# One decoder layer on eight cores: new instruction orders for all engines, and products that begin before the low part is ready

## Chip, cores and metric

The kernel runs on all eight cores of one Trainium2 chip. Each core gets four of the 32 sequences and all weights; the cores don't exchange anything. The time is device microseconds of the slowest core. Engines: PE is TensorE, DVE is VectorE, ACT is ScalarE, POOL is GpSimd, SP issues the DMAs.

## What is computed

```python
x = x + self_attention(layernorm(x))        # 16 heads; A = softmax(scores[n,e,a,b], axis=a); Out[n,e,a] = sum_b A[n,e,a,b] * V[n,e,a]
x = x + cross_attention(layernorm(x), ctx)  # 16 heads, band mask |i - j| <= 64, softmax over keys
x = x + moe(layernorm(x))                   # router softmax over 8 experts, top 2, renormalized, plus a bias of the probabilities
```

Tensors are 32 x 128 x 256 float32. The reshape in the self-attention is `Q.reshape(N, heads, L, dh)` without a transpose, so a head is a block of eight tokens, and the output of a token is its value times a weight (a sum of softmax terms); queries and keys must be laid out anew before scores can be formed.

## The kernel before

A core has four sequences in two pairs, g = 0 and g = 1; a tile holds 128 tokens of both sequences of a pair (128 x 512 with 256 channels each). Each engine runs a straight list of calls, written out at the end of its block: SP from line 376, POOL from 482, ACT from 667, DVE from 1051, PE from 1424. An engine works through its list in order, so a call whose wait is not yet met holds all calls behind it. The lists of the two pairs are interleaved: while one pair is in its self-attention, the other has its projections, and so on. Semaphores carry the data dependencies.

PSUM has eight banks. `BANK_USERS` (line 38) names, in PE's order, which result sits in which bank; `freed_before` (line 290) makes a producer wait until the bank's former user has been read. Changing PE's order thus needs a new table.

Projections of the self-attention, of the context and of the experts are computed as three products: an fp32 value is split into a high part, rounded to fp32r, and a low part, the remainder. `PRODUCTS` lists (weight part, activation part), and each entry is two matmuls (two blocks of 128 channels), so a result takes six. For activations PE turns them (`turn_h1`, `turn_c`, `turn_h3`), ACT writes the high part (`high`, line 533, semaphore `rounded`), and then DVE the low part (`low`, line 801, semaphore `emptied`). Before, a projection waits for `emptied`.

The steps for a pair g, in order of data:

- DVE `statistics1`, POOL `invert_deviation(1, g)` (variance to the power -1/2, line 477), DVE `normalize1`, PE `turn_h1`, ACT and DVE the two parts.
- PE `project_k1`, `project_q1` (two halves each), `project_v1`. ACT and DVE copy the halves of keys and queries out, SP lays them anew by DMA (`lay`, line 355: four DMAs each) after waiting for both halves, ACT or DVE orders the keys.
- PE `self_scores(g, j)` for j of 0 to 3 (16 small matmuls of 16 rows, for the units 2j and 2j + 1), DVE `self_max`, ACT `self_exps(g, u)` for u of 0 to 7 (four exponentials each), DVE `self_invert`, PE `self_weights(g, u)`. A unit's exponentials need the weights of the unit four before (`e1` has four slots).
- DVE `copy_w`, PE `turn_w`, DVE `place_w`, PE `spread_w`, DVE `weigh_v`, PE `project_o1`, DVE `add_x1` and `statistics2`, POOL `invert_deviation(2, g)`, DVE `normalize2`, PE `turn_h2`, ACT `copy_h2`, PE `project_q2`.
- Cross-attention in the same manner: `cross_scores`, `cross_max` (DVE, with the mask), `cross_exps` (ACT), `cross_turn` (PE), `copy_turned` (ACT or DVE), `cross_attend`, `divide_o2`, `project_o2`, `add_x2`, `statistics3`, `normalize3`, `turn_h3`.
- PE `route`, DVE the choice of two experts (`route_share` to `route_weights`), PE `run_experts(g, f)` for f of 0 to 7 (six matmuls of 512 columns each), and their weighted sum by DVE (`sum_experts`) or by ACT and POOL (`scale_experts`, `add_experts`).

SP's list matters here: it lays keys and queries of pair 0, loads the rest of the weights, then lays keys and queries of pair 1, and only then issues `load_context(1)`, the expert weights (`load_experts`, line 349; from the fifth on each waits for a low split) and the router. SP's list does not change. POOL splits each of the eight blocks of expert weights into a high and a low part (`split_experts_high`, line 443, and `split_experts_low`, line 448), and its list has the powers of the layer norms among these.

The context's turned tile has one buffer for both pairs: `high_c(1)` on ACT waits until `project_k2(0)` and `project_v2(0)` are done.

## Time and profile before

| | us |
|---|---|
| runs shown | 125.23, 125.28, 123.94 |
| the profiled execution | 123.94 |
| its span, slowest core (core 0) | 122.1 |
| spans of the other cores | 117.5 to 122.0 |
| PE busy | 103.6 (85%) |
| DVE busy | 87.0 (71%) |
| ACT busy | 74.5 (61%) |
| POOL busy | 43.4 (36%) |

Times in the rows are microseconds from the first instruction of a core. A row of a timeline merges neighbours of one kind (x4 is four of them) and has, in brackets, how long the engine stood idle before and what ended that. PEclk is the granted clock of TensorE as a share of 2.4 GHz. A busy PE is not PE at its peak, since matmuls are pipelined and the clock has two levels.

### The profile page before, as it was taken

What the parts mean: (1) busy time and instruction counts of PE and PEld (TensorE: products, weight loads), DVE (VectorE), ACT (ScalarE), POOL (GpSimd) and SP (SyncE); (2) the same over time, 40 slices, a digit from 0 to 9 for tenths busy, and PEclk for the clock granted to TensorE, in tenths of its full rate; (3) what the DMA queues carried; (4) which work ended last, traced back from release to release, by engine and by line L of the source; (5) the groups of instructions that cost most, each with busy time, mean ns of one, the idle gap of its engine ahead of it and who ended that gap; (6) DMA issues with size and microseconds to landing.
All of it is one profiled execution on the core that took longest, in us unless ns stands there. A gap on an engine that the chain in (4) does not pass through costs nothing.

```text
span 122.1 us, 2769 instructions; the slowest of 8 cores (117.5 to 122.1 us)
## 1 busy us (share of the span) xinstructions
PE 103.6 (85%) x858; PEld 80.9 (66%) x858; DVE 87.0 (71%) x329; ACT 74.5 (61%) x319; POOL 43.4 (36%) x63
## 2 busy tenths in 40 slices
PE   5847998999999993198796999978999996699990
PEld 2227987898878772175575677857877883677860
DVE  6685954557788690793999977988569889278632
ACT  4054575964999697041899999987975521402220
POOL 7902300071020999899405000020000645403640
PEclk9999999558999999959999999999999999959999
DMA  3884149852568434200000000000000000110002
GB/s 95 171 263 160 43 103 106 154 159 50 64 161 234 195 97 160 86 0 3 0 5 3 0 0 0 5 0 3 0 8 0 3 0 0 43 43 0 5 0 86
DMA packets 6574, 7.66 MB, mean 63 GB/s; under 512 B 928, under 2 KB 4512, under 8 KB 6560
## 3 DMA queue, kind: packets, MB, share of 16 engines
q1 hardware_dynamic: 6560, 7.49, 23.9%
q8 instruction: 7, 0.11, 0.4%
q14 instruction: 7, 0.06, 0.2%
HBM read 5.91 MB, written 0.52 MB: 53 GB/s over the span
## 4 chain that ended last, share of the span: by engine, by line
PE 48%; DVE 16%; DMA 12%; POOL 9%; issue 5%; SPq 5%; ACT 3%; DVEq 0%; ACTq 0%
PE bank L1419 16%; PE bank L1240 9%; DMA expert_raw<-experts 6%; DMA c_in<-ctx 6%; DVE bank L949 4%; POOL w_experts L450 4%; PE bank L1192 4%; PE bank L1334 4%; POOL w_experts L445 3%; PE bank L1308 3%; PE bank L1389 3%; PE bank L1365 3%; PE bank L1405 2%; DVE nmax L949 2%; SPq L361 2%
## 5 line engine op out<-in xcount | busy, mean ns | idle before, releaser
L1419 PE MATMUL bank<-w_experts,turned_h 128*128 128x512 f32 x96 | 25.2, 418 | 0.0
L604 ACT ACTIVATE e<-bank,nmax 128x128 f32<-128x128 f32 x64 | 22.5, 415 | 3.9 <-PE bank L1348 2.7
L620 ACT ACTIVATE e<-bank,nmax 128x128 f32<-128x128 f32 x64 | 22.5, 386 | 3.2 <-DVE nmax L949 3.2
L1419 PEld LDWEIGHTS bank<-w_experts,turned_h 128*128 128x128 f32 x96 | 18.8, 200 | 4.2 <-issue 0.2
L465 POOL TENSOR_TENSOR y<-y,scaled 128x256 f32<-128x256 f32 x14 | 10.3, 733 | 24.9 <-ACT scaled L657 18.0
L949 DVE CUSTOM_DVE_ANT_0 bank<-bank,mask 128x128 f32<-128x128 f32 x64 | 16.4, 324 | 2.6 <-PE bank L1365 2.6
L604 ACT ACTIVATION_READ_ACCUMULATOR e<-bank,nmax 128x1 f32 x64 | 16.3, 256 | 0.0
L620 ACT ACTIVATION_READ_ACCUMULATOR e<-bank,nmax 128x1 f32 x64 | 14.5, 226 | 0.0
L878 DVE TENSOR_REDUCE nmax<-bank 128x4 f32<-128x512 f32 x16 | 10.5, 679 | 4.1 <-PE bank L1334 4.1
L480 POOL TENSOR_TENSOR rstd<-rstd,minus_half 128x2 f32<-128x2 f32 x6 | 4.2, 700 | 24.7 <-DVE rstd L773 24.6
L657 ACT ACTIVATE scaled<-bank,r_c 128x256 f32<-128x256 f32 x14 | 5.8, 474 | 10.6 <-PE bank L1419 10.6
L445 POOL TENSOR_TENSOR w_experts<-expert_raw,one 128x512 fp32r<-128x512 f32 x8 | 8.3, 1039 | 11.0 <-DMA expert_raw<-experts 11.0
L1047 DVE SCALAR_TENSOR_TENSOR y<-bank,r_c,y 128x256 f32<-128x256 f32 x18 | 8.7, 483 | 3.7 <-PE bank L1419 3.0
L1192 PE MATMUL bank<-ident,h 128*128 128x128 f32 x24 | 3.9, 284 | 7.8 <-DVE h L779 7.7
L450 POOL TENSOR_TENSOR w_experts<-expert_raw,w_experts 128x512 fp32r<-128x512 f32 x8 | 10.1, 1272 | 0.2
L1334 PE MATMUL bank<-laid_queries,keys_by_head 16*128 16x128 f32 x128 | 9.6, 301 | 0.5 <-ACT keys_by_head L568 0.5
L1334 PEld LDWEIGHTS bank<-laid_queries,keys_by_head 16*128 16x128 f32 x128 | 8.2, 203 | 1.8 <-issue 0.8
L1192 PEld LDWEIGHTS bank<-ident,h 128*128 128x128 f32 x24 | 2.5, 140 | 9.9 <-DVE h L779 7.5
L949 DVE DVE_READ_ACCUMULATOR2_ANT nmax<- 128x1 f32 x64 | 9.0, 140 | 0.0
L1374 PE MATMUL bank<-ident,e 128*128 128x128 f32 x64 | 8.6, 277 | 0.3 <-ACT e L620 0.2
L1374 PEld LDWEIGHTS bank<-ident,e 128*128 128x128 f32 x64 | 7.1, 141 | 2.2 <-ACT e L620 1.2
L631 ACT ACTIVATE e_t<-bank 128x512 f32<-128x512 f32 x10 | 6.0, 622 | 1.2 <-PE bank L1374 1.2
(127 smaller groups left out, 195.7 us busy)
## 6 DMA issues: line engine op xcount, KB each, us to landing
expert_raw<-experts SPq DMA_DIRECT2D x8, 256.0 KB, 3.5
e<-w_split SPq DMA_DIRECT2D x3, 256.0 KB, 5.9
x_in<-x SPq DMA_DIRECT2D x2, 256.0 KB, 4.0
c_in<-ctx SPq DMA_DIRECT2D x2, 256.0 KB, 5.7
e_t<-w_split SPq DMA_DIRECT2D x1, 512.0 KB, 7.5
laid_keys<-keys SPq DMA_DIRECT2D x8, 64.0 KB, 2.7
laid_queries<-queries SPq DMA_DIRECT2D x8, 64.0 KB, 2.6
w_o<-w_out SPq DMA_DIRECT2D x1, 512.0 KB, 7.1
```

The lines of the kernel that those rows point to most:

```text
L445: nc.gpsimd.tensor_tensor(WE[:, 0, k], expert_raw[:, k % STAGED], one[:].to_broadcast([P, CHUNK]), ALU.mult)\
L450: nc.gpsimd.tensor_tensor(WE[:, 1, k], expert_raw[:, k % STAGED], WE[:, 0, k], ALU.subtract)\
L465: nc.gpsimd.tensor_tensor(y[g][:, b, :], y[g][:, b, :], scaled[:, n % SCALED, :], ALU.add).then_inc(added[b], 1)
L604: last = nc.scalar.activation(e1[:, n % SLOTS, k, :], held(f"s{u}", g)[:, k * P:(k + 1) * P], ACT.Exp, bias=nmax1[g][:, u, k:k + 1], scale ...
L620: last = nc.scalar.activation(e2[:, n % SLOTS, k, :], held(f"c{u}", g)[:, k * P:(k + 1) * P], ACT.Exp, bias=nmax2[g][:, u, k:k + 1], scale ...
L878: nc.vector.tensor_reduce(nmax1[g][:, u, :], held(f"s{u}", g).rearrange("p (s a) -> p s a", a=P), AX.X, ALU.max, negate=True).then_inc(sel ...
L949: last = nc.vector.tensor_tensor_reduce(scores, scores, mask[:], 1.0, MASKED, ALU.add, ALU.min, nmax2[g][:, u, s:s + 1])
L1192: last = nc.tensor.transpose(held(name, g)[:, k * P:(k + 1) * P], source[:, b, c * P:(c + 1) * P], ident[:])
L1240: last = nc.tensor.matmul(to, W[name][:, wp, c, m * P:(m + 1) * P], turned[:, xp, c, :], start=(k == 0 and c == 0), stop=(k == 2 and c == ...
L1334: last = nc.tensor.matmul(held(f"s{2 * j + b}", g)[:, k * P:(k + 1) * P], keys_by_head[row:row + HD, e % 8].rearrange("r c t -> r (c t)"), ...
L1374: last = nc.tensor.transpose(held(f"t{u}", g)[:, k * P:(k + 1) * P], e2[:, n % SLOTS, k, :], ident[:])
L1419: last = nc.tensor.matmul(held(f"f{f}", g), turned_h3[g][:, xp, c, b * TOK:(b + 1) * TOK], WE[:, wp, c * EX // 2 + f // PAIR, :], start=(k ...
```

## The change

All four lists of calls (POOL, ACT, DVE, PE) get a new order, and with PE's order the table of banks is new; SP's list stays. The order of the three products becomes high x high, low weight x high activation, high weight x low activation, and where `low` is given (keys and queries of the self-attention, and the router) PE waits for the high part first and for the low part only ahead of the third product. A function for an idle matmul, `keep_warm`, is defined and not called. Nothing else is added or removed: the counts of all other instructions stay.

Cut are the table of banks, the cross-attention's parts of the lists of ACT (`copy_turned` of units 2 and 6 of pair 0 and of 2 and 7 of pair 1 come to ACT, those of unit 4 of pair 0 and of 0, 4, 5 and 6 of pair 1 go to DVE, and `router_exps(0)` goes ahead of `cross_exps(1, 6)`) and DVE (`copy_q2_second(1)` goes behind `divide_o2(0)`, `cross_max(1, 4)` ahead of `normalize3(0)`, `router_max(0)` ahead of `cross_max(1, 7)`).

```diff
--- before.py
+++ after.py
...
@@ -492,21 +492,21 @@
             residual1(0)
             residual1(1)
             split_experts_high(0)
+            split_experts_low(0)
             split_experts_high(1)
-            split_experts_low(0)
+            split_experts_low(1)
             split_experts_high(2)
-            split_experts_low(1)
             split_experts_low(2)
             split_experts_high(3)
             split_experts_low(3)
             split_experts_high(4)
+            split_experts_low(4)
             invert_deviation(2, 0)
-            split_experts_low(4)
-            residual2(0)
             split_experts_high(5)
-            split_experts_low(5)
             split_experts_high(6)
             split_experts_high(7)
+            residual2(0)
+            split_experts_low(5)
             split_experts_low(6)
             split_experts_low(7)
             invert_deviation(2, 1)
@@ -670,18 +670,17 @@
             high_c(0)
             copy_k1_first(0)
             split_high("v1")
+            copy_q1_first(0)
             split_high("k2")
-            copy_q1_first(0)
+            high_h1(1)
             split_high("v2")
             add_v1(0)
-            high_h1(1)
             order_keys(0)
-            copy_k2_even(0)
+            copy_q1_first(1)
             copy_k1_first(1)
             self_exps(0, 0)
             self_exps(0, 1)
             self_exps(0, 2)
-            copy_q1_first(1)
             self_exps(0, 3)
             self_exps(0, 4)
             self_exps(0, 5)
@@ -689,11 +688,12 @@
             self_exps(0, 7)
             self_exps(1, 0)
             self_exps(1, 1)
+            self_exps(1, 2)
             high_c(1)
-            self_exps(1, 2)
             self_exps(1, 3)
             self_exps(1, 4)
             self_exps(1, 5)
+            copy_k2_even(0)
             self_exps(1, 6)
             self_exps(1, 7)
             copy_h2(0)
...
@@ -1049,71 +1048,71 @@
                         in1=y[g][:, b, :], op0=ALU.mult, op1=ALU.add).then_inc(added[b], 1)
 
             make_warm()
-            make_spreads()
             make_halves()
             statistics1(0)
             normalize1(0)
             split_low("k1")
+            low_h1(0)
+            statistics1(1)
             scale_biases()
+            split_low("q1")
+            copy_k1_second(0)
+            normalize1(1)
+            split_low("v1")
+            copy_q1_second(0)
+            split_low("k2")
+            low_h1(1)
+            split_low("v2")
             make_even_bias()
-            low_h1(0)
-            split_low("q1")
-            statistics1(1)
-            copy_k1_second(0)
-            split_low("v1")
-            split_low("k2")
-            copy_q1_second(0)
-            normalize1(1)
             low_c(0)
-            split_low("v2")
-            low_h1(1)
+            copy_q1_second(1)
+            make_spreads()
             self_max(0, 0)
             self_max(0, 1)
+            copy_k1_second(1)
+            self_invert(0, 0)
             self_max(0, 2)
-            copy_k1_second(1)
             self_max(0, 3)
             self_max(0, 4)
+            self_invert(0, 1)
             self_max(0, 5)
-            self_invert(0, 0)
-            self_invert(0, 1)
-            copy_q1_second(1)
             self_invert(0, 2)
-            copy_k2_odd(0)
+            self_max(0, 6)
+            self_max(0, 7)
+            order_keys(1)
+            self_invert(0, 3)
             add_v2(0)
-            self_invert(0, 3)
-            self_max(0, 6)
-            order_keys(1)
-            self_max(0, 7)
             add_v1(1)
             self_invert(0, 4)
+            self_max(1, 0)
+            self_max(1, 1)
             self_invert(0, 5)
             self_invert(0, 6)
-            self_max(1, 0)
+            self_max(1, 2)
             self_invert(0, 7)
-            self_max(1, 1)
+            self_max(1, 3)
             copy_w(0)
-            self_max(1, 2)
+            self_max(1, 4)
             place_w(0)
-            self_max(1, 3)
-            self_max(1, 4)
-            weigh_v(0)
-            low_c(1)
+            self_max(1, 5)
+            split_router()
             self_invert(1, 0)
             self_invert(1, 1)
             self_invert(1, 2)
-            self_max(1, 5)
+            weigh_v(0)
+            low_c(1)
+            self_invert(1, 3)
             add_x1(0)
             statistics2(0)
-            self_invert(1, 3)
             self_max(1, 6)
             self_max(1, 7)
             self_invert(1, 4)
             self_invert(1, 5)
             normalize2(0)
+            self_invert(1, 6)
             add_v2(1)
-            self_invert(1, 6)
             self_invert(1, 7)
-            split_router()
+            copy_k2_odd(0)
             copy_w(1)
             copy_k2_odd(1)
             place_w(1)
...
@@ -1182,7 +1182,7 @@
             sum_experts(1, 7)
         @block.tensor
         def _(pe):
-            PRODUCTS = ((0, 0), (0, 1), (1, 0))
+            PRODUCTS = ((0, 0), (1, 0), (0, 1))
 
...
+            def keep_warm(name, g):
+
+                wait(pe, *freed_before(name, g))
+                nc.tensor.matmul(held(name, g)[:, TOK2:2 * TOK2], ident[:], warm_in[:, 0:TOK2], start=True, stop=True)
+
...
-            def project_rows(name, g, turned, m, to):
+            def low_part(k, name, g):
+
+                if k == 2:
+                    pe.wait_ge(emptied[name], g + 1)
+
+            def project_rows(name, g, turned, m, to, low=None):
 
 
                 for k, (wp, xp) in enumerate(PRODUCTS):
+                    if low:
+                        low_part(k, low, g)
                     for c in range(C):
                         last = nc.tensor.matmul(to, W[name][:, wp, c, m * P:(m + 1) * P],
                                                 turned[:, xp, c, :],
@@ -1245,10 +1257,10 @@
             def project_half(name, m, g, turned):
 
                 pe.wait_ge(w_low[name], 1)
-                pe.wait_ge(emptied["turn_h1"], g + 1)
+                pe.wait_ge(rounded["turn_h1"], g + 1)
                 bank_name = name + "ab"[m]
                 wait(pe, *freed_before(bank_name, g))
-                project_rows(name, g, turned, m, held(bank_name, g)[:, 0:TOK2]).then_inc(filled[bank_name], 1)
+                project_rows(name, g, turned, m, held(bank_name, g)[:, 0:TOK2], low="turn_h1").then_inc(filled[bank_name], 1)
 
@@ -1397,10 +1409,11 @@
             def route(g):
                 if g == 0:
                     pe.wait_ge(router_ready, 2)
-                pe.wait_ge(emptied["turn_h3"], g + 1)
+                pe.wait_ge(rounded["turn_h3"], g + 1)
                 wait(pe, *freed_before("logits", g))
                 for b in range(PAIR):
                     for k, (wp, xp) in enumerate(PRODUCTS):
+                        low_part(k, "turn_h3", g)
                         for c in range(C):
...
@@ -1431,44 +1444,44 @@
             project_k1(0, 1)
             project_q1(0, 0)
             project_q1(0, 1)
+            turn_h1(1)
             project_v1(0)
-            turn_h1(1)
-            project_k2(0)
+            project_q1(1, 0)
+            project_q1(1, 1)
             project_k1(1, 0)
             self_scores(0, 0)
+            project_k1(1, 1)
             self_scores(0, 1)
-            project_k1(1, 1)
             self_scores(0, 2)
-            project_q1(1, 0)
-            project_q1(1, 1)
+            self_weights(0, 0)
+            self_scores(0, 3)
             project_v2(0)
-            self_weights(0, 0)
             self_weights(0, 1)
             self_weights(0, 2)
-            self_scores(0, 3)
+            project_v1(1)
             self_weights(0, 3)
-            project_v1(1)
             self_scores(1, 0)
+            self_weights(0, 4)
             self_scores(1, 1)
-            self_weights(0, 4)
+            self_scores(1, 2)
             self_weights(0, 5)
             self_weights(0, 6)
             self_weights(0, 7)
             turn_c(1)
             turn_w(0)
-            self_scores(1, 2)
+            project_k2(0)
             spread_w(0)
-            self_scores(1, 3)
-            project_o1(0)
             self_weights(1, 0)
             self_weights(1, 1)
+            self_weights(1, 2)
+            project_o1(0)
+            self_weights(1, 3)
+            self_scores(1, 3)
             project_k2(1)
-            self_weights(1, 2)
-            self_weights(1, 3)
             project_v2(1)
             self_weights(1, 4)
+            self_weights(1, 5)
             turn_h2(0)
-            self_weights(1, 5)
             self_weights(1, 6)
             self_weights(1, 7)
             project_q2(0, 0)
@@ -1479,53 +1492,53 @@
             project_q2(0, 1)
             project_o1(1)
             cross_turn(0, 0)
+            cross_turn(0, 1)
             cross_scores(0, 2)
+            cross_attend(0, 0)
+            cross_turn(0, 2)
             cross_scores(0, 3)
-            cross_turn(0, 1)
-            cross_turn(0, 2)
+            turn_h2(1)
             cross_turn(0, 3)
-            turn_h2(1)
-            cross_attend(0, 0)
+            cross_turn(0, 4)
             project_q2(1, 0)
+            cross_attend(0, 1)
+            cross_turn(0, 5)
+            cross_scores(1, 0)
+            cross_turn(0, 6)
+            cross_scores(1, 1)
+            cross_turn(0, 7)
+            cross_attend(0, 2)
+            turn_r(0)
+            cross_attend(0, 3)
             project_q2(1, 1)
-            cross_attend(0, 1)
-            cross_scores(1, 0)
-            cross_turn(0, 4)
-            cross_turn(0, 5)
-            cross_turn(0, 6)
-            cross_turn(0, 7)
-            turn_r(0)
-            cross_attend(0, 2)
-            cross_attend(0, 3)
-            cross_scores(1, 1)
             project_o2(0)
             cross_turn(1, 0)
             cross_turn(1, 1)
-            cross_turn(1, 2)
             cross_scores(1, 2)
             cross_scores(1, 3)
+            cross_turn(1, 2)
             cross_turn(1, 3)
             turn_h3(0)
             cross_attend(1, 0)
             cross_attend(1, 1)
             route(0)
+            cross_turn(1, 4)
             run_experts(0, 0)
-            cross_turn(1, 4)
-            cross_turn(1, 5)
             run_experts(0, 1)
             run_experts(0, 2)
-            cross_attend(1, 2)
+            cross_turn(1, 5)
             cross_turn(1, 6)
             cross_turn(1, 7)
-            run_experts(0, 3)
+            cross_attend(1, 2)
             turn_r(1)
             cross_attend(1, 3)
+            run_experts(0, 3)
+            project_o2(1)
             run_experts(0, 4)
-            project_o2(1)
             run_experts(0, 5)
             run_experts(0, 6)
+            turn_h3(1)
             run_experts(0, 7)
-            turn_h3(1)
             route(1)
             run_experts(1, 0)
             run_experts(1, 1)
```

## Rows read from the trace of the kernel before

**Rows 1.** Cores view: span and mean granted TensorE clock of two cores.

```profile
core 0: 122.1 us, clock 0.944
...
core 4: 117.6 us, clock 0.956
```

**Rows 2.** Timeline of SP's DMA issues, 10 to 53 us: start, us, engine, line, out<-in.

```profile
15.56 2.47 SPq L361 DMA_DIRECT2D laid_queries<-queries  x4
...
23.09 2.48 SPq L361 DMA_DIRECT2D laid_keys<-keys  x4
...
27.95 2.48 SPq L361 DMA_DIRECT2D laid_queries<-queries  x4
...
31.85 2.00 SPq L352 DMA_DIRECT2D expert_raw<-experts  x2
```

**Rows 3.** Timeline of POOL, 31 to 53 us; in brackets idle before, and releaser.

```profile
35.78 1.04 POOL L445 TENSOR_TENSOR w_experts<-expert_raw,one 128x512 fp32r<-128x512 f32 x1 [7.94 <-DMA expert_raw<-experts]
...
39.86 1.04 POOL L445 TENSOR_TENSOR w_experts<-expert_raw,one 128x512 fp32r<-128x512 f32 x1 [3.04 <-DMA expert_raw<-experts]
...
48.91 0.70 POOL L480 TENSOR_TENSOR rstd<-rstd,minus_half 128x2 f32<-128x2 f32 x1
```

**Rows 4.** Timeline of DVE, first 58 us.

```profile
2.14 1.40 DVE L923 COPY spread_group<-group_of_row 128x256 f32<-128x256 f32 x1
...
20.00 1.89 DVE L878 TENSOR_REDUCE nmax<-bank 128x4 f32<-128x512 f32 x3 [2.72 <-PE bank L1334]
...
49.72 1.59 DVE L779 TENSOR_SCALAR h<-x,moments,rstd 128x256 f32<-128x256 f32 x2 [3.91 <-POOL rstd L480]
...
52.74 0.96 DVE L756 TENSOR_TENSOR router_t<-router_raw,router_t 128x16 fp32r<-128x16 f32 x1
...
57.37 0.30 DVE L949 CUSTOM_DVE_ANT_0 bank<-bank,mask 128x128 f32<-128x128 f32 x1 [1.29 <-PE bank L1365]
```

**Rows 5.** Timeline of DVE in core 4, from 52 us: its first cross maximum.

```profile
52.77 0.30 DVE L949 CUSTOM_DVE_ANT_0 bank<-bank,mask 128x128 f32<-128x128 f32 x1 [1.39 <-PE bank L1365]
```

**Rows 6.** Timeline of PE, first 21 us.

```profile
10.07 0.63 PE L1192 MATMUL bank<-ident,c_in 128*128 128x128 f32 x4 [1.46 <-DMA c_in<-ctx]
...
13.48 1.66 PE L1240 MATMUL bank<-turned_h,w_v 128*128 128x256 f32 x12
...
18.80 2.29 PE L1334 MATMUL bank<-laid_queries,keys_by_head 16*128 16x128 f32 x32 [0.47 <-ACT keys_by_head L568]
```

**Rows 7.** Groups of instructions: busy us, mean ns, idle before and releasers.

```profile
L604 ACT ACTIVATE e<-bank,nmax 128x128 f32<-128x128 f32 x64 | 22.5, 415 | 3.9 <-PE bank L1348 2.7 <-DVE nmax L878 1.2
...
L1348 PE MATMUL bank<-e,rsum 128*32 128x128 f32 x128 | 5.9, 303 | 0.2
...
L1297 PE MATMUL bank<-w_o,turned_o 128*128 128x256 f32 x16 | 4.0, 392 | 0.9 <-DVE turned_o L912 0.9
```

**Rows 8.** Tile view of e: durations min/median/max ns, first and last start us.

```profile
L604 ACT ACTIVATE e<-bank,nmax x64: 358/411/527, 20.8 to 47.6; 128x128 f32<-128x128 f32 x64
```

**Rows 9.** Stretches, core 5: us, busy by engine, PEclk, DMA share, GB/s.

```profile
21.00:31.00 10.00, 10.00 (x59) 9.10 (x60) 5.32 (x13) 6.17 (x33) 2.52 (x2) 0.50 0.60 127
```

**Rows 10.** Timeline of PE, 95.5 to 122 us.

```profile
96.12 1.89 PE L1319 MATMUL bank<-w_o,o 128*128 128x256 f32 x8
...
102.69 0.66 PE L1192 MATMUL bank<-ident,h 128*128 128x128 f32 x4 [0.55 <-DVE h L779]
...
104.76 1.50 PE L1405 MATMUL bank<-router_t,turned_h 128*128 128x8 f32 x12 [1.41 <-DVE turned_h L803]
...
106.12 12.79 PE L1419 MATMUL bank<-w_experts,turned_h 128*128 128x512 f32 x48
```

**Rows 11.** Stretches, core 0, columns as in the group of core 5.

```profile
80.00:84.00 4.00, 3.05 (x56) 1.98 (x48) 3.31 (x16) 3.31 (x14) 0.70 (x1) 1.00 0.00 0
...
106.30:110.00 3.70, 3.70 (x10) 2.88 (x10) 2.57 (x15) 0.61 (x4) 0.00 (x0) 0.55 0.10 35
...
114.00:119.00 5.00, 4.90 (x22) 3.74 (x20) 2.00 (x5) 1.18 (x3) 2.94 (x4) 1.00 0.01 3
```

36 lines of the change are left out of this document (18 added, 18 removed), and 40 rows, old and new, of the table BANK_USERS.

## Prediction

> **What bounds the kernel now.** I read the span first, then the queues in the order of their waits, then the stages by granted clock. The profiled run took 123.94 us, 1.84 us more than the 122.1 us span of its slowest core, core 0 [rows 1]; sums below are made against it. The two other runs shown were 125.23 and 125.28 us, so the median lies 1.3 us above my base; I add about half of that at the end.
>
> Four stages follow one another: self-attention (to 57.4 us), cross-attention (to about 82), the first pair's experts among the rest of the cross-attention (to 106.3), the second pair's experts (to 119). In the first, a long chain leaves the compute engines: the second pair's keys and queries must be laid out by DMA before SP may issue the context and the expert weights. SP begins to lay keys at 23.09, waits for the queries until 27.95, and issues the first experts at 31.85 [rows 2]. POOL gets the first at 35.78 and the second at 39.86, and from there splits experts without a pause; the power `invert_deviation(2, 0)` stands behind them and runs at 48.91 [rows 3]. VectorE waits 3.91 us for it before normalize2(0) at 49.72 [rows 4], and TensorE and ScalarE stand still behind that. The first cross maximum runs at 57.37 [rows 4].
>
> That this start sets the end is seen in another core of the same run: core 4 has its first cross maximum at 52.77 [rows 5] and spans 117.6 us [rows 1], so 64.8 us follow in it and 64.7 in core 0. What the first stage gains arrives at the end, as long as the rest is not made longer.
>
> **The change part by part.**
>
> *Start, and the order of products.* The count of matmuls stays. Products with the high part of the activations now go first and only the last two of six wait for the low part. For the first keys this buys nothing: they stand behind turn_c(0), which waited for the context's DMA until 10.07 [rows 6]. Moving make_spreads from VectorE's head buys nothing for the same reason; where it stands now, VectorE idled 2.72 us for scores ahead of its first maximum, and that hides it. Without that cover it would cost its longest instruction at least, 1.40 us, and about 1.8 in all [rows 4]. `keep_warm` is defined and never called: zero.
>
> *Queries and keys of the second pair.* Turn_h1(1) goes ahead of v1(0) and k2(0) goes far back. V1's twelve matmuls take 1.66 us from 13.48 [rows 6]; with the turn (0.63) before them they end near 15.9. The two query halves and the first key half, six matmuls or half of that each, then end near 18.5. The first scores can't start earlier than 18.80, since the first queries are laid from 15.56 [rows 2] and landed then. One score group takes half of 2.29 [rows 6], the other key half 0.85; with hand-overs 20.9. VectorE copies it behind make_spreads and two maxima: 22.0, against 23.09. The queries are long done, so SP goes on without its wait: 22.0 + 2.5 + 2.5 + 1.4 (context) gives experts at 28.4, 3.4 us sooner [rows 2]. Bounds: 2.4 us (core 4 issued 2.45 sooner than core 0 and won 4.6 us at the first cross maximum), and 4.0 if DMAs are issued at the shortest of their rows.
>
> *POOL's order.* Each low split now follows its high split. The power has five lows ahead instead of four, but the first low (1.27 us) falls into the wait between 36.82 and 39.86 [rows 3]; from the second expert on, four highs and four lows remain as before. So it costs nothing, and with experts 3.4 us sooner the power starts at 45.5 and ends at 46.2. Normalize2(0) took 1.59 us [rows 4]; I take 1.5: 47.7. Residual2(0) goes back past three splits; its user, add_x2(0), comes some 25 us later.
>
> *TensorE after the first pair.* K2(0) now stands between turn_w(0) and spread_w(0), and scores(1, 3) behind o1(0). Call X the end of the first pair's last exponential. From X TensorE has: one unit's weights 0.4, turn_c 0.65, turn_w 0.3, k2 1.7 as v1's, spread 1.0 (half of o1's matmuls), three units' weights 1.1, o1 2.0, weights 0.4, scores 1.15, k2 and v2 1.7 each, two weights 0.8 [rows 6, 7]: 12.9 us to turn_h2(0). From the end of normalize2(0) to the first cross maximum were 6.06 us [rows 4]; I take off 1.0 (q2's half ran at half clock after the long idle) and 0.5 (a unit's weights now go earlier): 4.5. So the first cross maximum comes at the later of 47.7 + 4.5 = 52.2 and X + 17.4.
>
> *X.* First exponential near 20.9; 64 exponentials ran from 20.8 to 47.6 with 3.9 us of waits [rows 7, 8], 0.363 from one to the next: 32 take 11.6, X = 32.5 without waits. But every core ran part of this stage at 1.2 GHz: granted 0.50 for the ten microseconds from 21 in core 5 [rows 9]. There unit 5's exponential waits for the weights of unit 1, which now stand behind v2(0): 2.8 us for v2 at half clock, some 4 us of waits in all, X = 36.0 and the cross maximum at 53.4. Bounds 49.9 to 53.4, with 52.2 from POOL beside them. As the slowest of eight cores counts, I take 53.2: 4.2 us gained. The router split (0.96 us its second instruction, behind POOL [rows 4]) moves from 52 us to about 36; there it stands ahead of the inversions that release weights and exponentials, and has some 1.4 us before TensorE, still on k2 and spread, asks for them; I cost it at nothing, and at 1 us if its own DMA is late.
>
> *Cross-attention.* The sixteen maxima, their copies and exponentials stay; ScalarE gives one of ten copies of turned exponentials to VectorE (0.6 us). Walking the new lists with the old durations gives o2(1) between 0.5 us sooner and 0.6 later, relative to the first cross maximum. I take zero and keep plus or minus 1.
>
> *The last turn.* Run_experts(0, 4) goes behind o2(1), and turn_h3(1) ahead of run_experts(0, 7). Before, TensorE stood 0.55 us ahead of the turn and 1.41 us between turn and route [rows 10]; now expert work of about 1.5 us covers the second gap. The turn waits for normalize3(1), 4.7 us after o2(1) ended [rows 10]; three expert units of 1.4 us fill most of that. From o2(1) to the second pair's experts I count 8.0 us (4.7, turn 0.7, a unit 1.4, route 1.3), against 8.1: zero within error. The clock is the larger item. After those gaps 106.3 to 110 ran at a granted 0.55 (ten matmuls in 3.7 us), while 114 to 119 ran at 1.00 with 22 in 4.9, 0.223 each [rows 11]. At that, 48 take 10.7 us, against 12.79 [rows 10], which overlaps the route by 0.2: 1.9 us if it holds. Bounds 0 (the clock falls, or VectorE's sums can't follow) and 1.9. For 1.9 speaks the stretch from 80 to 84, with transposes and idle time (3.05 of 4 us busy), at 1.00 [rows 11]; I take it.
>
> The Trainium skill speaks against that last step: TensorE: Matmul & The Clock Gate, Part 4: PE-mode transpose, states that transposes do not count as busy for the gate as other matmuls do. By that, the turn ahead of the last experts would not keep the clock, and the sum would lack the 1.9 us. The stretch from 80 to 84, many transposes at full clock, doesn't bear it out but doesn't refute it.
>
> Sum: 123.94 - 4.2 + 0 - 1.9 = 117.8; with half the distance to the median, 118.4 us.
>
> **Rivals.** *The clock falls again* in the last stage, because the turn, the route of 8-column matmuls and any wait for normalize3(1) are too light: 118.4 + 1.9 = 120.3. For it: it did so before, in core 0 [rows 11]; against: most of the gap is filled. Chance 0.22.
>
> *The experts don't come sooner*, as their DMAs or POOL are held by something else: the second took 4 us longer than the first [rows 3]. Then the power stays near 48.9 and only the 1.0 + 0.5 after it remain, some in doubt: first cross maximum one to two us sooner, 121 to 122. Chance 0.13.
>
> *It does not do what it says*: both fail, within 1% of before. Chance 0.08.
>
> *Slower.* One mechanism: weights of units 1 and 3 stand behind v2(0) and v1(1), so a slow TensorE stops ScalarE, and X grows. X + 17.4 passes 57.37 when X passes 40.0; to be 1% slower with the last stage unchanged X must pass 41.2, nine microseconds of waits in 32 exponentials. Before, all 64 waited 3.9 us [rows 7]; it decides only if half clock holds for far more than the ten microseconds of core 5, about 127 us then. Chance 0.05.
>
> **How the numbers follow.** The forecast has 0.52. Its own range is 116.4 to 119.6: X and the DMA bounds give about 1 us each way, the cross stage another. With the clock's fall (0.22) and most of the late experts (0.13) the range goes from 116.4 to 122.8. A difference of 1% is about what a measurement of this kernel can tell from none. Faster by over 1%: 0.52 + 0.22 + 0.13 = 0.87; within 1%: 0.08; slower: 0.05.
>
> **What would show it.** Right: SP issues the first experts near 28.4; POOL's power starts at 45 to 46; VectorE waits for it under 2 us; first cross maximum at 52 to 53.5 in core 0's like; no idle over 0.5 us between turn_h3(1) and route(1); granted 1.00 through the last 48 matmuls. Wrong: ScalarE waiting over 4 us for weights in the first pair, a gap of over 1 us ahead of turn_h3(1) with 0.5 granted after it, or more than 66 us from first cross maximum to end.

## The result and the profile after

The changed kernel takes 118.26 us, the median of 13 runs (116.08 to 120.29); the kernel before, in the same comparison, 124.95 us (123.43 to 126.6, 14 runs). The ratio is 0.9393, 95% interval 0.9325 to 0.9462; like every ratio below, it is over the fast runs alone (four of the 13 here), while the medians are over all runs, and so it is a little under the quotient of the medians, 0.946. The forecast was 118.4 us, so the total was met. Not all of its terms were.

The profiled execution took 117.98 us. Both profiles were cut at the same four events in each of the eight cores, and the times averaged over the cores:

| stretch, mean over eight cores | before | after | change | forecast |
|---|---|---|---|---|
| start to first cross maximum | 55.1 | 53.2 | -1.9 | -4.2 |
| first cross maximum to the end of o2(1) | 40.65 | 38.95 | -1.7 | 0 +- 1 |
| end of o2(1) to the second pair's first expert matmul | 8.4 | 7.5 | -0.9 | 0 |
| the last 48 expert matmuls | 12.9 | 11.2 | -1.7 | -1.9 |

The sum, -6.2 us, is also the change of the mean span: 120.3 to 114.1 us. In core 0, the slowest in both profiles, for which the forecast was made, the four changes are 2.1, 1.7, 0.6 and 1.6 us.

The first row is the least certain. Two experiments below (e1, e2) have the same first stage as the changed kernel and show 54.4 and 54.2 us; two others (e3, e7) have the old one and show 55.5 and 55.2. Over all these profiles the stage gained 1.5 us (55.3 against 53.8), and a difference of 1 us between two single profiles at this event is not shown.

First the timeline of SP's issues, core 0 of the changed kernel, which answers to [rows 2]:

```profile
22.20 2.50 SPq L361 DMA_DIRECT2D laid_keys<-keys  x4
24.88 3.23 SPq L361 DMA_DIRECT2D laid_queries<-queries  x4
...
28.84 0.94 SPq L352 DMA_DIRECT2D expert_raw<-experts  x2
```

The experts were issued at 28.84 (forecast 28.4), and SP's wait ahead of the queries is gone. Next the timeline of VectorE in core 0, against [rows 4], and of POOL, against [rows 3]:

```profile
30.40 0.69 DVE L834 COPY keys_by_head<-laid_keys 128x1024 f32<-128x1024 f32 x1 [3.49 <-DMA laid_keys<-keys]
...
47.61 0.17 DVE L772 TENSOR_SCALAR rstd<-moments 128x2 f32<-128x2 f32 x1
...
55.28 0.30 DVE L948 CUSTOM_DVE_ANT_0 bank<-bank,mask 128x128 f32<-128x128 f32 x1 [0.90 <-PE bank L1377]
```

```profile
47.86 0.70 POOL L480 TENSOR_TENSOR rstd<-rstd,minus_half 128x2 f32<-128x2 f32 x1 [2.40 <-DVE rstd L772]
```

In core 0 a wait has changed hands. Before, VectorE waited 3.91 us for POOL's power [rows 4]; now POOL stands 2.40 us for VectorE's statistics. Cores 3, 4 and 5 show the same with 1.85, 0.46 and 1.26 us; in the other four POOL still does not wait, and its power is what comes late. And VectorE has a new wait, 3.49 us, for the second pair's laid keys. What follows from it on TensorE stands in its timeline, core 0 and then core 3 of the same run, with two rows of ScalarE from each core for X, the end of the first pair's last exponential:

```profile
31.24 0.66 PE L1360 MATMUL bank<-e,rsum 128*32 128x128 f32 x8 [2.85 <-DVE rsum L886]
...
34.42 3.10 PE L1346 MATMUL bank<-laid_queries,keys_by_head 16*128 16x128 f32 x32
...
50.82 0.66 PE L1192 MATMUL bank<-ident,h 128*128 128x128 f32 x4
```

```profile
33.64 1.72 PE L1346 MATMUL bank<-laid_queries,keys_by_head 16*128 16x128 f32 x32
...
47.14 0.66 PE L1192 MATMUL bank<-ident,h 128*128 128x128 f32 x4
```

```profile
33.06 0.37 ACT L604 ACTIVATE e<-bank,nmax 128x128 f32<-128x128 f32 x1
33.31 0.21 ACT L604 ACTIVATION_READ_ACCUMULATOR e<-bank,nmax 128x1 f32 x1
```

```profile
33.44 0.37 ACT L604 ACTIVATE e<-bank,nmax 128x128 f32<-128x128 f32 x1
33.69 0.21 ACT L604 ACTIVATION_READ_ACCUMULATOR e<-bank,nmax 128x1 f32 x1
```

X is 33.4 in core 0 and 33.8 in core 3. From X to turn_h2(0) core 3 needs 13.3 us (forecast 12.9), core 0 17.4. The stretches show why; columns as in [rows 9], the granted clock is third from the end; first core 0, then core 3:

```profile
21.00:31.00 10.00, 7.26 (x99) 6.08 (x97) 5.66 (x13) 9.77 (x56) 2.54 (x2) 0.98 0.87 169
31.00:41.00 10.00, 9.76 (x98) 8.10 (x99) 6.11 (x18) 5.88 (x34) 7.12 (x7) 0.50 0.81 215
...
101.69:107.00 5.31, 5.31 (x25) 4.41 (x25) 3.84 (x24) 0.98 (x5) 1.01 (x2) 1.00 0.07 25
107.00:113.00 6.00, 5.86 (x26) 4.50 (x24) 4.24 (x11) 2.14 (x6) 4.42 (x6) 1.00 0.01 3
```

```profile
21.00:31.00 10.00, 10.00 (x85) 8.53 (x84) 5.76 (x14) 8.34 (x49) 3.02 (x3) 0.50 0.83 196
31.00:41.00 10.00, 9.96 (x145) 8.18 (x144) 8.09 (x22) 9.22 (x51) 9.67 (x9) 0.99 0.61 184
```

Both run ten microseconds at 1.2 GHz. Core 3 does so ahead of X, where ScalarE's exponentials set most of the pace: from the first exponential to X it takes 13.4 us, core 0 12.2, and core 2, where ScalarE never waits in between, 11.2. So 1 to 2 us of the half clock show. Core 0 does so mostly after X, where TensorE is the chain, and the same two groups of scores take 3.10 us instead of 1.72. First cross maximum: 51.6 in core 3, 55.28 in core 0.

Core 2 is as late as core 0, with 55.32 us, but by another way. Its clock was 1.00 from 31 to 41 us. There POOL, still splitting experts, ran the power late, TensorE stood 3.27 us for what hangs on it, and ran the stretch behind turn_h2(0) at 1.2 GHz. POOL, TensorE, the stretch and VectorE in core 2:

```profile
46.53 0.71 POOL L480 TENSOR_TENSOR rstd<-rstd,minus_half 128x2 f32<-128x2 f32 x1
```

```profile
49.49 0.86 PE L1192 MATMUL bank<-ident,h 128*128 128x128 f32 x4 [3.27 <-DVE h L778]
```

```profile
49.80:53.20 3.40, 3.40 (x25) 2.14 (x22) 2.61 (x8) 1.51 (x3) 3.40 (x4) 0.50 0.00 0
```

```profile
55.32 0.30 DVE L948 CUSTOM_DVE_ANT_0 bank<-bank,mask 128x128 f32<-128x128 f32 x1 [1.39 <-PE bank L1377]
```

From turn_h2(0) to the first cross maximum core 2 needs 5.83 us, each of the other seven 4.46. The last two rows of core 0's stretches (1.00 to the end) answer to [rows 11]. Last the end of TensorE's timeline in core 0, against [rows 10]:

```profile
92.33 1.89 PE L1331 MATMUL bank<-w_o,o 128*128 128x256 f32 x8
93.86 4.46 PE L1432 MATMUL bank<-w_experts,turned_h 128*128 128x512 f32 x18
98.56 0.66 PE L1192 MATMUL bank<-ident,h 128*128 128x128 f32 x4 [0.23 <-DVE h L778]
98.97 1.63 PE L1432 MATMUL bank<-w_experts,turned_h 128*128 128x512 f32 x6
100.44 1.40 PE L1418 MATMUL bank<-router_t,turned_h 128*128 128x8 f32 x12
101.69 11.17 PE L1432 MATMUL bank<-w_experts,turned_h 128*128 128x512 f32 x48
```

The gap of 1.41 us between turn and route is gone, 0.23 us are left ahead of the turn, and the last 48 take 11.17 us, in all eight cores.

### The profile page after: what moved, and what is told of

Same layout as the page of the kernel before. It is cut to its first block, busy times and chain, and to the rows that moved or that the text cites. A ratio compares the mean times of both kernels' runs of the same rounds, so it can differ in the third digit from the quotient of the medians.

```text
span 116.2 us, 2769 instructions; the slowest of 8 cores (112.4 to 116.2 us)
## 1 busy us (share of the span) xinstructions
PE 102.7 (88%) x858; PEld 79.5 (68%) x858; DVE 84.9 (73%) x330; ACT 74.2 (64%) x318; POOL 43.1 (37%) x63
## 4 chain that ended last, share of the span: by engine, by line
PE 58%; DMA 14%; DVE 13%; issue 6%; SPq 4%; ACT 3%; DVEq 0%; ACTq 0%
PE bank L1432 16%; DMA laid_keys<-keys 8%; DMA c_in<-ctx 6%; PE bank L1386 6%; PE bank L1346 5%; PE bank L1377 5%; PE bank L1192 4%; PE bank L1401 4%; PE bank L1360 3%; PE bank L1309 3%; PE bank L1331 3%; PE bank L1252 3%; DVE h L778 3%; PE bank L1320 3%; PE bank L1418 2%
## 5 line engine op out<-in xcount | busy, mean ns | idle before, releaser
L1432 PE MATMUL bank<-w_experts,turned_h 128*128 128x512 f32 x96 | 23.3, 396 | 0.0
L1432 PEld LDWEIGHTS bank<-w_experts,turned_h 128*128 128x128 f32 x96 | 17.7, 188 | 3.7 <-issue 0.2
L604 ACT ACTIVATION_READ_ACCUMULATOR e<-bank,nmax 128x1 f32 x64 | 15.8, 249 | 0.0
L620 ACT ACTIVATION_READ_ACCUMULATOR e<-bank,nmax 128x1 f32 x64 | 15.8, 247 | 0.0
L1346 PE MATMUL bank<-laid_queries,keys_by_head 16*128 16x128 f32 x128 | 10.4, 340 | 0.8 <-ACT keys_by_head L568 0.8
L1346 PEld LDWEIGHTS bank<-laid_queries,keys_by_head 16*128 16x128 f32 x128 | 9.1, 237 | 2.3 <-issue 1.2
L1386 PE MATMUL bank<-ident,e 128*128 128x128 f32 x64 | 9.4, 279 | 0.3 <-ACT e L620 0.3
L1360 PE MATMUL bank<-e,rsum 128*32 128x128 f32 x128 | 6.5, 324 | 3.0 <-DVE rsum L886 2.8
L1210 PE MATMUL bank<-r_wide 128*128 128x512 f32 x8 | 6.5, 963 | 1.5 <-DVE r_wide L939 1.5
L454 POOL TENSOR_TENSOR x_in<-x_in,brow 128x512 f32<-128x512 f32 x2 | 2.5, 1292 | 13.6 <-DMA brow<-bias_row 13.6
```

Of the source, the lines that this page charges most:

```text
L604: last = nc.scalar.activation(e1[:, n % SLOTS, k, :], held(f"s{u}", g)[:, k * P:(k + 1) * P], ACT.Exp, bias=nmax1[g][:, u, k:k + 1], scale ...
L620: last = nc.scalar.activation(e2[:, n % SLOTS, k, :], held(f"c{u}", g)[:, k * P:(k + 1) * P], ACT.Exp, bias=nmax2[g][:, u, k:k + 1], scale ...
L1346: last = nc.tensor.matmul(held(f"s{2 * j + b}", g)[:, k * P:(k + 1) * P], keys_by_head[row:row + HD, e % 8].rearrange("r c t -> r (c t)"), ...
L1360: last = nc.tensor.matmul(held("w", g)[k * BLOCK:(k + 1) * BLOCK, 0:P], rsum1[:, at:at + BLOCK], e1[:, n % SLOTS, k, :], start=(u == 0), s ...
L1386: last = nc.tensor.transpose(held(f"t{u}", g)[:, k * P:(k + 1) * P], e2[:, n % SLOTS, k, :], ident[:])
L1432: last = nc.tensor.matmul(held(f"f{f}", g), turned_h3[g][:, xp, c, b * TOK:(b + 1) * TOK], WE[:, wp, c * EX // 2 + f // PAIR, :], start=(k ...
```

## The experiments

"Rest" is the time from first cross maximum to the second pair's first expert matmul; it and the two other stage columns are means over the eight cores of one profile. Medians are over all runs of a comparison, with that of the kernel before in brackets; a ratio with its interval is given in the text where there is one.

| kernel | median us (before) | first cross maximum | rest | last 48 |
|---|---|---|---|---|
| before | 124.95 | 55.1 | 49.05 | 12.9 |
| changed | 118.26 (124.95) | 53.2 | 46.4 | 11.2 |
| changed, again | 118.35 (125.33) | 53.2 | 46.4 | 11.2 |
| e1 old last turn | 123.34 (125.63) | 54.4 | 48.1 | 12.85 |
| e2 new first stage only | 123.88 (125.63) | 54.2 | 48.0 | 12.8 |
| e3 old first stage only | 121.14 (125.63) | 55.5 | 46.4 | 11.2 |
| e7 before, gap filled | 124.01 (125.63) | 55.2 | 49.3 | 11.2 |
| e4 old POOL order | 117.43 (125.33) | 53.7 | 46.4 | 11.2 |
| e6 plain loads late | 118.88 (125.33) | 53.8 | 46.4 | 11.2 |
| e8 copy of keys late | 120.23 (125.33) | 55.0 | 46.4 | 11.2 |
| e9 bulk loads early | 118.89 (124.56) | 52.8 | 46.4 | 11.2 |
| e10 more idle matmuls | 119.94 (124.56) | 52.9 | 46.4 | 11.2 |
| e11 turn_c(0) late | 117.37 (124.56) | 52.4 | 46.4 | 11.2 |
| e12 e9, e11 and one more | 117.84 (124.62) | 52.4 | 46.4 | 11.2 |

Wherever the rest is the new one, it and the last 48 are the same in every kernel; all that varies then is the first stage, and in its column a difference of 1 us is not shown, as said above.

**e1, the last turn.**

```diff
-            project_o2(1)
             run_experts(0, 4)
+            project_o2(1)
             run_experts(0, 5)
             run_experts(0, 6)
-            turn_h3(1)
             run_experts(0, 7)
+            turn_h3(1)
```

> The changed kernel with TensorE's last turn put back: turn_h3(1) behind the seventh expert unit of the first pair and project_o2(1) behind the fifth, as before the change; all else as changed. Theory A (the last turn's order keeps the clock): the gap between turn and route comes back, the granted clock falls below 0.7 over the first microseconds of the second pair's experts, their 48 matmuls take about 12.8 us instead of 11.2, and the kernel takes 1.6 to 2.2 us more than the changed one, about 120.2 us. Rival B (the clock holds because the cross-attention before it now runs with fewer pauses, wherever the last turn stands): the 48 matmuls stay at 11.2 to 11.5 us and the time within 0.6 us of the changed kernel, 118.3 us.

TensorE's timeline and stretches, core 7 of e1:

```profile
101.23 2.15 PE L1418 MATMUL bank<-router_t,turned_h 128*128 128x8 f32 x12 [0.69 <-ACT turned_h L535]
103.24 14.02 PE L1432 MATMUL bank<-w_experts,turned_h 128*128 128x512 f32 x48
```

```profile
104.00:108.00 4.00, 4.00 (x11) 3.11 (x10) 3.15 (x21) 0.23 (x2) 0.00 (x0) 0.50 0.10 33
```

Theory A, and more than it said: the clock falls again in seven of the eight cores, the last 48 cost 1.7 us more and the rest 1.7 us more. The time is 0.9866 of before (0.9784 to 0.9948), against 0.9393: some 5.9 us, where the profiles show 3.4 in these two columns. The first cross maximum, in a part that e1 doesn't touch, was 1.2 us later in this profile, and the last 48 differ by core from 11.2 to 14.0 us, so that the slowest of eight pays more than the mean. How the other 2.5 us divide stays open.

Core 4 of e1 had the same gaps and kept 1.00, so the old order lets the clock fall often, not always:

```profile
101.06 0.66 PE L1192 MATMUL bank<-ident,h 128*128 128x128 f32 x4 [0.57 <-DVE h L778]
102.40 1.78 PE L1418 MATMUL bank<-router_t,turned_h 128*128 128x8 f32 x12 [0.69 <-ACT turned_h L535]
104.04 11.17 PE L1432 MATMUL bank<-w_experts,turned_h 128*128 128x512 f32 x48
```

**e2 and e3, the two halves.** Every engine's list was cut at the first cross scores.

TensorE's list at the cut, e2 against the changed kernel, and the start of e3's:

```diff
 (e2)
             cross_turn(0, 0)
-            cross_turn(0, 1)
             cross_scores(0, 2)
-            cross_attend(0, 0)
-            cross_turn(0, 2)
             cross_scores(0, 3)
+            cross_turn(0, 1)
+            cross_turn(0, 2)
...
 (e3)
             project_q1(0, 1)
-            turn_h1(1)
             project_v1(0)
-            project_q1(1, 0)
-            project_q1(1, 1)
+            turn_h1(1)
+            project_k2(0)
             project_k1(1, 0)
...
```

> The new order up to the first cross scores on every engine (and the new order of products), and the order of before from there to the end. Theory A (the first stage gave about half of what I forecast, since the second pair's keys land late): first cross maximum of the slowest core near 55.3 us as in the changed kernel, the time about 2 us below the kernel before, 122.9 us. Rival B (the whole forecast of 4.2 us came from this stage and core 0's profile was an unlucky one): about 120.8 us, first cross maximum near 53.2 us. Rival C (the stage gives nothing alone): within 0.6 us of before, 125 us.

> The order of before up to the first cross scores (POOL's too), and from there the new order of cross-attention and last turn; new order of products. Theory A (cross-attention 1.7 us, way to the last experts 0.6 us and last experts 1.6 us all belong to the order of that part): 3.5 to 3.9 us below the kernel before, 121.2 us; last 48 matmuls 11.2 us. Rival B (the cross-attention's 1.7 us were a consequence of the earlier experts and of the first stage, only the last turn stays): 1.6 to 2.2 us below before, 123 us.

E3 has ratio 0.9712 (0.9634 to 0.979), 3.6 us: theory A. E2 gains 1.75 us by the medians, near theory A, but its four runs lie between 121.27 and 125.58, there is no interval, and its slowest core reached the first cross maximum at 58.3, not near 55.3; its profile is 0.9 us sooner there and 1.0 us shorter in the rest. By e3, then, the larger part of the gain lies behind the first cross scores, where I had forecast only the clock. E1 (new cross-attention, old last turn) and e2 (both old) have the same rest, 48.1 and 48.0: so the new order of the cross-attention is worth nothing that these profiles show, as forecast, and 1.0 us of the 2.6 comes from something that both share and before lacks.

**e7, the clock by itself.** The kernel before with its second gap filled.

```diff
             turn_h3(1)
+            keep_warm("logits", 1)
+            keep_warm("logits", 1)
+            keep_warm("logits", 1)
+            keep_warm("logits", 1)
+            keep_warm("logits", 1)
             route(1)
```

> The kernel before with five more matmuls of 512 columns, on data that nobody reads, between turn_h3(1) and route(1), where TensorE stood 1.41 us. Nothing else is changed. Theory A (the gap ahead of the route lets the clock fall, and the fall costs the last experts 1.6 us): with the gap filled the 48 last matmuls take about 11.2 us, the time falls by 1 to 1.6 us, to 123.6 us, less what the idle matmuls themselves put ahead of the route. Rival B (the 1.6 us hang on the order of the expert units and what VectorE has to sum, not on the clock): last 48 matmuls stay at 12.7 us, time unchanged or up to 0.8 us more. Rival C (the gap ahead of the turn is enough to lose the clock): matmuls of the fill at half clock, no gain.

TensorE's timeline, core 0 of e7:

```profile
104.33 2.32 PE L1215 MATMUL bank<-r_wide,ident 128*128 128x256 f32 x10
106.31 1.59 PE L1410 MATMUL bank<-router_t,turned_h 128*128 128x8 f32 x12
107.75 11.17 PE L1424 MATMUL bank<-w_experts,turned_h 128*128 128x512 f32 x48
```

(The fill's matmuls have 256 columns, not 512 as the expectation says.) Theory A: 11.2 us in every core (12.5 to 13.7 before), with nothing but the fill, although the rest grew by 0.2. The time agrees, 1.6 us less by the medians (124.01 against 125.63), but of four runs from 121.49 to 124.26 there is no interval: the stage shows the effect, the time alone doesn't.

**The first stage: e6, e8, e9.** Is it the late keys?

```diff
 (e6)
-            load_plain()
             lay_k1(1)
 ...
             load_router()
+            load_plain()
 (e8)
-            order_keys(1)
             self_invert(0, 3)
             add_v2(0)
             add_v1(1)
             self_invert(0, 4)
+            order_keys(1)
 (e9)
             load_first(2)
+            load_row_biases()
+            load_plain()
             lay_k1(0)
             lay_q1(0)
-            load_row_biases()
-            load_plain()
```

> The changed kernel itself, unedited, on the same chip as the next three, so that they can be set against it. Every theory: about 0.94 of the kernel before; VectorE waits 1 to 3.5 us for the second pair's laid keys in the profiled core, first cross maximum at 51 to 55.5 us by core.

> The changed kernel with one move in SP's list: the two loads of plain weights (512 KB together) are issued behind the router instead of ahead of the second pair's laid keys. Theory A (the first stage gave half of what I forecast because the laid keys queue in the DMA engines behind these loads, VectorE stands up to 3.5 us for them and everything behind it, so X is 38 instead of 36): the laid keys land within 3 us of their last issue, VectorE's wait at the copy of keys falls under 1 us, the first cross maximum comes 1.5 to 2.5 us sooner (mean over the cores 51 to 51.8 against 53.3), the time about 116.5 us, ratio to before 0.922 to 0.93. Rival B (the copy's wait is covered: POOL's power, due near 45 to 46 us, sets the stage anyway): wait gone, first cross maximum within 0.5 us of the changed kernel, time the same. Rival C (the loads only move the crowding to the experts): experts land later, POOL's power at 47 or later, no gain or a loss of 1 us.

> The changed kernel with VectorE's copy of the second pair's laid keys moved behind self_invert(0, 3), add_v2(0), add_v1(1) and self_invert(0, 4); the DMAs stay. Theory A (the cost of the late keys is mostly that the first pair's inversions stand behind the copy on VectorE): weights of units 3 and 4 come up to 3 us sooner, first cross maximum 0.5 to 1.5 us sooner, time 117 to 117.7 us. Rival B (TensorE's list, with scores(1, 0) ahead of weights(0, 4), meets the same late keys one step on): time within 0.5 us of the changed kernel, with TensorE or VectorE waiting for the keys in another place.

> The changed kernel with the row biases and the two plain weights (896 KB) issued right behind the first weights, near 5 us, instead of ahead of the second pair's laid keys; the experts keep their place. The move of the plain loads behind the router took VectorE's wait away but put the experts back by it, so that POOL's power came at 46.3 and 47.6 us in two of the cores looked at. Theory A (the late keys cost the first stage about 2 us, once the experts are not pushed back in their stead): VectorE's wait for the keys under 0.5 us, power at 43 to 45 us, first cross maximum 51 to 52 us on the mean of the cores (53.3 in the changed kernel), time 116 to 117 us. Rival B (what spreads the cores is where TensorE runs at half clock, not the keys): mean first cross maximum 52.8 to 53.8 us, time within 0.6 us of the changed kernel. Rival C (the bulk now delays the first pair's laid keys): first scores 0.5 us or more later, time up to 1 us more.

E6: in cores 3 and 0 VectorE copies the keys at 26.4 without a wait, and the first cross maximum is at 50.4 and 50.7 us, as theory A had it; but in cores 2 and 6 the experts, now behind the plain loads, brought POOL's power to 47.56 and 46.30. POOL and then TensorE in core 2:

```profile
47.56 0.70 POOL L480 TENSOR_TENSOR rstd<-rstd,minus_half 128x2 f32<-128x2 f32 x1
```

```profile
50.52 1.12 PE L1192 MATMUL bank<-ident,h 128*128 128x128 f32 x4 [3.27 <-DVE h L778]
```

Behind that wait the clock fell as it did in core 2 of the changed kernel: cores 1, 2 and 6 of e6 need 7.04 to 7.05 us from turn_h2(0) to the first cross maximum, the others 4.46. So rival C outweighed A. E8 is rival B and worse: TensorE's list meets the keys at scores(1, 0), TensorE stands there, and POOL waits 4.50 us for the statistics. TensorE and POOL in core 0 of e8:

```profile
33.99 1.41 PE L1346 MATMUL bank<-laid_queries,keys_by_head 16*128 16x128 f32 x16 [1.35 <-DVE keys_by_head L834]
```

```profile
49.01 0.70 POOL L480 TENSOR_TENSOR rstd<-rstd,minus_half 128x2 f32<-128x2 f32 x1 [4.50 <-DVE rstd L772]
```

E9 takes the wait away without pushing the experts back. VectorE in core 0 of e9:

```profile
27.63 0.69 DVE L834 COPY keys_by_head<-laid_keys 128x1024 f32<-128x1024 f32 x1
```

The keys' transfers took at most 2.6 us from issue to landing in core 0, against 6.7 in the changed kernel. The Trainium skill, DMA: Bandwidth & Descriptors, section Queues, rings and completion order, says that each DMA engine consumes a queue's descriptors in ring order; by that, keys issued behind 896 KB wait for them, and these two runs agree. Yet the mean first cross maximum came only 0.4 us sooner, at 52.8 (rival B's number), and the ratio is 0.958 (0.9483 to 0.9677): no gain, if anything a loss. In all eight cores of e9 POOL no longer waits for VectorE, so POOL's power is now what comes late.

**Where the half clock falls.** The granted clock of the stretch 31 to 41 us was under 0.9 in 22 of the 56 cores of the seven kernels whose keys arrive late (changed, changed again, e1, e2, e4, e10, e11), in 7 of 8 of e8, in 2 of 24 of e6, e9 and e12, which have the wait taken away, and in none of 24 with the old first stage (before, e3, e7). So the late keys can put the half clock behind X: they stop VectorE and through it TensorE (2.85 us ahead of 31.24 in core 0 of the changed kernel), and the fall follows.

Without that wait the half clock moves on, it does not go. TensorE then stands longer for POOL's power, and 9 of the 24 cores of e6, e9 and e12 run at 1.2 GHz behind turn_h2(0): they need 5.5 to 7.05 us from there to the first cross maximum, where every core without that fall needs 4.46. Of the 56 cores with late keys 5 do so, core 2 of the changed kernel among them, and of the 8 of e8 none.

**e10, e11, e12 and e4.**

```diff
 (e10)
             warm_up(2)
+            warm_up(3)
             turn_h1(0)
-            warm_up(3)
+            warm_up(4)
+            warm_up(5)
+            warm_up(6)
 (e11)
-            high_c(0)
             copy_k1_first(0)
             split_high("v1")
             copy_q1_first(0)
+            high_c(0)
...
-            turn_c(0)
             project_k1(0, 0)
             project_k1(0, 1)
             project_q1(0, 0)
             project_q1(0, 1)
+            turn_c(0)
 (e12) e9 and e11, and on VectorE
             low_h1(0)
+            split_low("q1")
             statistics1(1)
             scale_biases()
-            split_low("q1")
 (e4)
-            split_experts_low(0)
             split_experts_high(1)
-            split_experts_low(1)
+            split_experts_low(0)
             split_experts_high(2)
+            split_experts_low(1)
...
-            split_experts_low(4)
             invert_deviation(2, 0)
+            split_experts_low(4)
+            residual2(0)
             split_experts_high(5)
+            split_experts_low(5)
             split_experts_high(6)
             split_experts_high(7)
-            residual2(0)
-            split_experts_low(5)
```

> The changed kernel with four more idle matmuls of 512 columns in the first 10 us: one more ahead of turn_h1(0), three more ahead of turn_c(0), where TensorE stood up to 1.3 and 2.3 us. Theory A (these two gaps let the clock fall, at 20 to 24 us in most cores, and the half clock is what makes the first cross maximum 51 to 57 us instead of the 49.6 us of the one core seen without any fall): most cores show 1.00 from 15 to 40 us, mean first cross maximum near 50.5 to 51.5 us, time 114.5 to 116.5 us. Rival B (the clock falls because of what follows: the 0.9 us ahead of the first scores and the light weights): the stretches of 0.50 stay, turn_c(0) comes up to 1 us later in some cores, time 118 to 119 us.

> The changed kernel with turn_c(0) moved on TensorE behind the first pair's keys and queries, and ScalarE's high_c(0) behind copy_q1_first(0). Theory A (my costing of the new product order at nothing rested on the first keys standing behind turn_c(0), which waits 0.6 to 2.3 us for the context's DMA): the first keys start near 8.6 us instead of 9.7 to 11, first scores 1 to 1.5 us sooner, time 1 to 1.8 us less than the changed kernel. Rival B (the query weights, split on VectorE until 11.3 us, hold TensorE instead): first scores at most 0.4 us sooner, time within 0.5 us.

> The changed kernel with the two moves that each took a wait out of its first stage, and the one that the second of them uncovered: row biases and plain weights issued behind the first weights; turn_c(0) behind the first pair's keys and queries (high_c(0) with it); on VectorE split_low of q1 ahead of statistics1(1), since TensorE waited 1.0 us for it. Theory A (the waits add up): first scores near 17.5 us, keys copied without a wait near 26, POOL's power at 42 to 44, mean first cross maximum 50.5 to 51.5 us, time 115 to 116.5 us, below the changed kernel. Rival B (whatever comes sooner, TensorE loses it again at half clock or POOL sets the stage): mean first cross maximum 52 to 53 us, time 117 to 118.5 us. Rival C (the bulk delays the first pair's laid keys, which now come sooner): first scores not sooner than 18.5 us.

> The changed kernel with POOL's list as it was before. Theory A (POOL's own order costs and gains nothing, as I put it: the power has to wait for VectorE's statistics in most cores): within 0.5 us of the changed kernel. Rival B (the power and residual2(0) ahead of four splits cost the changed order a split or more): 0.7 to 1.3 us less. Rival C (low split before the power in the new order is what lets the experts start in time): 0.7 us or more above the changed kernel.

E10 is rival B: with the two early gaps filled, all eight cores still ran part of 20 to 41 us at 1.2 GHz, and the ratio, 0.9464 (0.933 to 0.9598), can't be told from the changed kernel's. E11: TensorE in core 3:

```profile
8.46 1.85 PE L1252 MATMUL bank<-turned_h,w_k 128*128 128x256 f32 x12
11.32 1.70 PE L1252 MATMUL bank<-turned_h,w_q 128*128 128x256 f32 x12 [1.01 <-DVE w_q L748]
...
17.87 1.16 PE L1346 MATMUL bank<-laid_queries,keys_by_head 16*128 16x128 f32 x16
```

The first scores start at 17.8 to 18.1 in every core (17.9 to 20.9 in the changed kernel's two profiles), the mean first cross maximum 0.8 us sooner, no more than profiles with one first stage differ; the ratio, 0.9447 (0.935 to 0.9545), can't be told from the changed kernel's. The mechanism was theory A's, its size not: the keys now wait 2.8 to 4.3 us in every core. E12 removes that too. Stretches, POOL and VectorE in core 5 of e12, which had the full clock throughout:

```profile
31.00:41.00 10.00, 7.71 (x97) 5.97 (x97) 6.05 (x15) 9.26 (x52) 7.54 (x7) 1.00 0.72 199
```

```profile
45.04 0.70 POOL L480 TENSOR_TENSOR rstd<-rstd,minus_half 128x2 f32<-128x2 f32 x1
```

```profile
45.85 2.10 DVE L778 TENSOR_SCALAR h<-x,moments,rstd 128x256 f32<-128x256 f32 x2 [0.77 <-POOL rstd L480]
...
52.45 0.30 DVE L948 CUSTOM_DVE_ANT_0 bank<-bank,mask 128x128 f32<-128x128 f32 x1 [0.89 <-PE bank L1377]
```

Rival B: VectorE waits for POOL again, and POOL, fed by the experts' DMAs, sets 52.45 although nothing else is late. In all eight cores of e12 POOL runs the power without waiting for VectorE, and four of them lose another 1.0 to 1.9 us at 1.2 GHz behind turn_h2(0). E12's ratio is 0.9462 (0.9356 to 0.9567): none of the four versions with a ratio beats the changed kernel measurably.

E4 has no ratio. Its median lies 0.9 us below that of the repeated changed kernel, rival B's number, but the runs overlap (115.43 to 118.80 against 117.37 to 119.59) and its first cross maximum is not sooner in its one profile: whether the old order of POOL is better stays open. Two things in it do differ. POOL waits for VectorE ahead of the power in all eight cores (0.56 to 3.92 us), so POOL is never what is late there. And normalize2(0) is shorter, 1.26 us against 1.72 to 2.09; first VectorE in core 0 of the changed kernel, then of e4:

```profile
49.04 1.73 DVE L778 TENSOR_SCALAR h<-x,moments,rstd 128x256 f32<-128x256 f32 x2
```

```profile
50.07 1.26 DVE L778 TENSOR_SCALAR h<-x,moments,rstd 128x256 f32<-128x256 f32 x2
```

From the start of the power to the end of normalize2(0) it is 2.90 us in every core of the changed kernel, 2.44 in e4 and 2.40 before. POOL runs three high splits beside it in the changed kernel, a low split in the two others. E4 together with early bulk loads, which leave POOL alone to be late, was not run.

## Why the prediction was right and where it was not

- **Start and the order of products, costed at nothing: failed in part.** That the first keys stand behind turn_c(0) was right; e11 moves it away, and scores come sooner. But I looked only there. The same order serves the route: it waited 1.41 us for `turned_h L803`, the low part [rows 10], and in e1, with the old last turn, 0.69 us for `turned_h L535`, the high part, and then pauses once more in its middle for the low part. From the turn to the first expert matmul that leaves 0.6 of the 1.0 us that e1 and e2 share (2.45 against 3.06 us on the mean). It is argued from these rows; the order of products was not undone alone. The other 0.4 us, ahead of o2(1), stay open.
- **The first stage, 4.2 us, gave 1.9 (2.1 in core 0): the step that failed is what follows X, the 17.4 us.** The experts' issue (28.84 for 28.4) was right, and POOL's power came at 44.1 to 46.5 us in the four cores where POOL did not wait for VectorE (45.5 forecast). X itself, 32.4 to 34.5, came at the early end of what I gave it (32.5 to 36.0): in the cores that ran at half clock from about 21 us on (1, 3, 4 and 7) ScalarE waited 2.0 to 2.5 us between its exponentials, not 4. What I took for fixed was the way after it. I placed the half clock ahead of X, because core 5 had it there [rows 9]; the late keys moved it behind X in cores 0 and 5, where TensorE alone is the chain, and it cost core 0 some 4 us (17.4 instead of 13.3 from X to turn_h2(0)). The rows for it were at hand: I let SP go on sooner past the queries, without asking what the keys' transfers now stand behind. A second term failed in core 2: I took off 1.0 us for the half clock behind turn_h2(0), and there it came back (5.83 us for the 4.5 forecast). In the repeated changed kernel the slowest core, with its first cross maximum at 57.0, is of this second kind: POOL's power came at 47.7, and the clock fell behind turn_h2(0).
- **The other branch, 52.2 us by POOL, came out near, partly by luck**: e12 shows it bare, 52.45, but from a power that started 0.5 us sooner than forecast, at 45.04. From the start of the power to the first cross maximum I had 6.7 us, and the cores of the changed kernel with a full clock there need 7.41. The term that is too small is normalize2(0), ended 2.90 us after the power's start where I had 2.2; 0.5 of it comes with POOL's new order, by e4, which I had costed at nothing. The branch also says why e9 and e12 gained little: with the keys on time, POOL lies close behind, and waiting for it lets the clock fall again. Mending the keys alone could add little to the 1.9 us.
- **Cross-attention at zero**: its new order is worth zero (e1 against e2). But the stretch up to o2(1) got 1.7 us shorter, 1.4 of them (e1 against the changed kernel) as run_experts(0, 4) left it, and my walk of the lists had missed that.
- **The last turn, order at nothing, clock 1.9 us.** The clock measured 1.7, and e7 shows it by itself. The order was mis-sized: 1.7 us by e1. I had written that expert work covers the gap between turn and route, then counted from o2(1) to the last experts alone and found no change, without crediting the unit that no longer stands ahead of o2(1). Of the 1.7, 0.8 come from the unit in the gap (1.4 us less up to o2(1), 0.6 more between turn and route), 0.5 from the route (1.77 to 1.26 us) and 0.3 from the sooner turn. The route's part is mostly not the clock: it takes 1.64 us in six cores of e1, core 4 with its full clock among them, since it pauses there for the low part, and in the changed kernel a unit of experts covers that.
- **The rule on transposes** that I set against this step (the Trainium skill, TensorE: Matmul & The Clock Gate, Part 4: PE-mode transpose) is not tested here: the four transposes of the turn, 0.66 us, have dense expert matmuls close on both sides, and the clock stayed at 1.00.
- **The total** came out because the first stage's missing 2.3 us and the 2.6 us that I had not seen in the rest nearly cancel; that is luck. The forecast for slower was not near: X stayed far under the 41.2 us at which it would have decided.
